# Reordering one pipelined turn and storing each group's rows in two halves

## The chip, the cores and the metric

The kernel runs on one core of a Trainium2 chip. The metric is device time in microseconds (us) of one execution. Five engines work side by side, each in the order of its own program: TensorE (PE in the profile, with its weight loads as PEld), VectorE (DVE), ScalarE (ACT), GpSimd (POOL) and SyncE (SP), which here only issues DMAs. They meet at semaphores: an instruction waits until a counter has reached a value, and whatever stands behind it on its engine waits with it.

## The reference, cut to what matters

A small language-model layer: token embedding from a table that is quantised row by row, a Mamba-2 block (projection, convolution of four taps, state-space product in chunks of 128, gate, RMS norm, output projection) and a mixture of experts with two sets of four experts.

```python
h = tok_ref(x, table)                       # 64 sequences x 128 tokens x 192 values
h = h + attn_ref(layernorm(h), ...)         # zxbcdt = f @ in_proj.T; conv; silu; ssd; y*silu(z); rms; out_proj; + f
h = h + ffn_ref(layernorm(h), ...)          # common experts for all, unique experts for the dropped tokens

# in ffn_ref
route_c = argmax(softmax(h @ Wsc + bsc)); dropped = rank within expert >= capacity
out = common + dropped * unique             # each: gelu(x @ W1[e] + b1[e]) @ W2[e] + b2[e]
```

## The kernel before

The work has two stages. **Stage A** (about the first 775 us) runs everything up to the router over 16 groups of four sequences (512 tokens). **Stage B** gathers the tokens of one expert in tiles of 256, runs the expert and scatters the result.

Stage A is a software pipeline written out by hand: `pipeline(body)` calls each engine's `body` for turns t = 0 to 19, and in turn t five groups are at work at once, g1 = t to g5 = t - 4. g1 is normalised and transposed, g2 = t - 1 is projected and convolved, g3 = t - 2 goes through the state-space product, g4 = t - 3 through the output projection and its residual, g5 = t - 4 through the second norm and the router. The order of the calls at the end of each `body` is the order of the engine's program; nothing is planned by a tool.

What the steps that matter do, by engine:

- **PE.** `project(m)`, m = 0 to 7, makes 128 columns of the projection of g2 each; the pairs (0,1), (2,3), ... share the weight rows 128 to 191, two halves of which lie one above the other in `win_b`, so that `xt_b`, the transposed values 128 to 191, is kept twice, in partitions 0 to 63 and 64 to 127. `cbx(j)` and `y(j)` belong to chunk j of g3, `seg(j)` multiplies `rows_s` by `rows_t` for its decays. `out_product(q)` makes the output projection of two sequences of g4 in `misc`. `to_tp(g1, 1, half)` transposes g1's normalised values into the bank `tp`; for half 1 it writes the 64 rows twice. `step_sums` adds up g2's time steps, `prefixes` the router's counts.
- **ACT.** `decays(j)` is Exp, `silus()` is Silu over all of `xbc` and a third of `zs`, `start(m)` takes `project(m)` out of its bank, `rounded(t + 1)` starts the next group, `from_tp(g1, 1, half)` copies `tp` into `xt_a` and `xt_b`, `sum_rows()` makes `rows_t` and `rows_s` from `step_sums`. Exp and Silu need different tables, so a table load stands before the first of each in a turn.
- **DVE.** `conv(m)` is three multiply-adds for each of five banks, `softplus()` gives the time steps, `residual(q)` adds two sequences of `misc` to `hx` into the left half of `hr`, `pick()` and `places()` route g5, `weights(j)` and `y(j)` serve the state-space product.
- **SP.** Once in a turn it waits for the second norm of g5 and stores that group's rows, 192 residual and 192 normalised values side by side, 768 KB, into `hr_dram`. `hr` has two buffers; `residual(0)` waits for the store of the group two before it (`s_st`).

The ends of the bodies, ACT and PE, before:

```python
silus(); start(6); from_tp(g1, 1, 0); start(7); from_tp(g1, 1, 1); sum_rows()         # ACT
project(6); cbx(3); out_product(1); to_tp(g1, 1, 0); project(7); to_tp(g1, 1, 1)      # PE
y(3); step_sums(); prefixes()
```

`to_tp(g1, 1, 1)` waits until ACT has copied half 0 out of `tp`. `out_product(1)` waits for `residual(0)`, which frees `misc`. `sum_rows` waits for `step_sums`, and `seg(0)` of the next turn for `sum_rows`.

Of the kernel before, what the change touches and what calls it, by code (L numbers as in the profile page):

```python
# [24 lines left out]
P = 128  # L25
SEQS, L = 64, 128
NT = SEQS * L
D = 192
DB = D - P
GS = 4  # L30
# [47 lines left out]
def wait_apart(eng, sem, value, marks):  # L78

    if not (isinstance(value, int) and value <= 0):  # L80
        eng.wait_ge(sem, value)
        if not isinstance(value, int):
            eng.sem_inc(marks, 1)
# [31 lines left out]
def build(nc, A, out):  # L115
    with ExitStack() as ctx:
# [240 lines left out]
        @block.sync  # L357
        def _(sp):
            sp.dma_start(xids[:, :], A["x_t"]).then_inc(s_ids, 16)
            for dst_, src in (  # L360
                (win_a[:, :], A["w_in"][0:P, :]), (win_b[0:DB, :], A["w_in"][P:D, :]), (win_b[DB:P, :], A["w_in"][P:D, :]),
                (cw[:, :, :], A["conv_w"].rearrange("(m p) k -> p m k", p=P)),
                (cb[:, :], A["conv_b"]),
                (nega[:, :], A["a_log"]), (dskip[:, :], A["d_skip"]),
                (nw[:, :], A["norm_w"]), (gate[:, :], A["gate"]),
                (wo[:, :, :], A["w_out"].rearrange("(m p) n -> p m n", p=P)),
                (wr_a[:, :], A["w_route"][0:P, :]), (wr_b[:, :], A["w_route"][P:D, :]),
                (wd_a[:, :], A["w_dt"][0:P, :]), (wd_b[:, :], A["w_dt"][P:D, :]),
                (wq[:, :], A["w_sq"]), (side_c[:, :], A["side_c"]),
                (seg_c[:, :, :], A["seg_c"].rearrange("p (k n) -> p k n", k=2)),  # L370
                (w4[:, :], A["w4"]), (iota[:, :], A["iota"]), (base_e[:, :], A["base_e"]),
            ):
                sp.dma_start(dst_, src).then_inc(s_wa, 16)

            sp.wait_ge(s_const, 1)
            sp.dma_start(list_u.rearrange("(p n) o -> p (n o)", p=P), fill[:, :]).then_inc(s_fill, 16)
            sp.dma_start(hr_dram[NT:NT + P, :], zrow[:, :]).then_inc(s_fill, 16)

            sp.wait_ge(s_xn, 1)
            load_biases(sp, (b1s, b2s), ("b1c", "b2c"), s_wc)  # L380
            for e in range(NE):
                load_expert(sp, e, (w1a, w1b, w2s), ("w1c", "w2c"), s_wc)

            def body(t, g1, g2, g3, g4, g5):
                if g5 is not None:

                    sp.wait_ge(s_xn2, g5 + 1)
                    sp.dma_start(hr_by_seq[:, GS * g5:GS * (g5 + 1), :], hr[:, g5 % 2, :, :]).then_inc(s_st[g5 % 2], 16)
            pipeline(body)

            experts_sp(sp)
# [3 lines left out]
        def _(pool):  # L395
# [160 lines left out]
                    list_dropped(i - LISTING, v, SEQS - sum(LIST_V) * LIST_T)  # L556

            for p in range(2):
                wait_apart(pool, s_st[p], CREDIT + 16 * (NG // 2), marks_pool)
            pool.wait_ge(s_tab, 1)  # L560
            turn(0, 0, 0, body)
            turn(0, 1, 1, body)
# [34 lines left out]
        def _(act):  # L597
# [6 lines left out]
            def rounded(g):  # L604

                act.wait_ge(s_q, g + 1)
                wait(act, s_hx, g)
                for j in range(GS):
                    last = nc.scalar.activation(h0[:, j, :], gath[:, g % 2, j, :], ACT.Identity, bias=magic[:, 0:1],
                                                scale=q1[:, 2, j:j + 1])  # L610
                last.then_inc(s_rd, 1)

            def body(t, g1, g2, g3, g4, g5):
# [91 lines left out]
                def from_tp(g, k, half):  # L705

                    rows = (P, DB)[half]
                    if g is None:
                        return
                    if k == 2:  # L710
                        act.wait_ge(s_tr2, 2 * g + half + 1)
                        wait(act, s_side, side_turns(t))
                        nc.scalar.copy((x2t_a, x2t_b)[half][:, :], tp[0:rows, :]).then_inc(s_x2t, 1)
                    else:
                        act.wait_ge(s_tr1, 2 * g + half + 1)
                        wait(act, s_mm, (XT + ZT) * (g - 1))
                        nc.scalar.copy((xt_a, xt_b)[half][:, g % 2, :], tp[:, :]).then_inc(s_xt, 1)

                def copy_side():

# [43 lines left out]
                decays(3)  # L764
                if t + 1 < NG:
                    rounded(t + 1)

                silus()
                start(6)
                from_tp(g1, 1, 0)  # L770
                start(7)
                from_tp(g1, 1, 1)
                sum_rows()

            rounded(0)
            pipeline(body)
# [47 lines left out]
        def _(pe):  # L824
# [5 lines left out]
            def body(t, g1, g2, g3, g4, g5):  # L830
# [78 lines left out]
                def project(m):  # L909

                    if g2 is None:
                        return
                    p = g2 % 2
                    if m == 0:
                        pe.wait_ge(s_xt, 2 * (g2 + 1))
                    if m < 2:
                        wait(pe, s_zc, ZT * (g2 - 1) + m + 2)
                    elif m - 2 < XT:
                        pe.wait_ge(s_cv, XT * g2 + m - 1)
                    else:  # L920
                        pe.wait_ge(s_zc, ZT * g2 + m - 1 - XT)
                    column = lambda m_: INNER + m_ * P if m_ < XT else (m_ - XT) * P
                    mmul(mm[m % 2][:, :], win_a[:, column(m):column(m) + P], xt_a[:, p, :], start=True, stop=False)  # L923
                    if m % 2 == 1:
                        for n in range(2):
                            r, c0 = slice(n * DB, (n + 1) * DB), column(m - 1 + n)
                            mmul(mm[n][:, :], win_b[r, c0:c0 + P], xt_b[r, p, :], start=False, stop=True).then_inc(s_mm, 1)  # L927
# [15 lines left out]
                def to_tp(g, k, half):  # L943

                    if g is None:
                        return
                    rows, c0 = (P, DB)[half], half * P
                    n = side_turns(t)
                    if half == 0:

                        pe.wait_ge((s_xn, s_xn2)[k - 1], g + 1)
                        if k == 2:
                            wait(pe, s_x2t, CREDIT + 2 * g)
                            wait(pe, s_xt, 2 * cap(t))
                            wait(pe, s_sdc, n)
                        else:
                            wait(pe, s_xt, 2 * g)
                            wait(pe, s_x2t, CREDIT + 2 * (t - 3))
                            if n is not None:
                                pe.wait_ge(s_sdc, n + 1)  # L960
                    else:
                        pe.wait_ge((s_xt, s_x2t)[k - 1], (0, CREDIT)[k - 1] + 2 * g + 1)
                    for j in range(GS):
                        src = xn[:, j, c0:c0 + rows] if k == 1 else hr[:, g % 2, j, D + c0:D + c0 + rows]
                        last = nc.tensor.transpose(tp[0:rows, j * L:(j + 1) * L], src, ident[:, :])  # L965
                        if k == 1 and half == 1:
                            last = mmul(tp[DB:P, j * L:(j + 1) * L], src, ident[:, :], start=True, stop=True)  # L967
                    last.then_inc((s_tr1, s_tr2)[k - 1], 1)

                def prefixes():  # L970
# [38 lines left out]
                cbx(3)  # L1009
                out_product(1)  # L1010
                to_tp(g1, 1, 0)
                project(7)
                to_tp(g1, 1, 1)
                y(3)
                step_sums()
                prefixes()

            pipeline(body)
# [96 lines left out]
        def _(dve):  # L1115
# [54 lines left out]
            def body(t, g1, g2, g3, g4, g5):  # L1170
# [97 lines left out]
                def residual(q):  # L1268
                    if g4 is None:
                        return  # L1270
                    p = g4 % 2
                    if q == 0:
                        dve.wait_ge(s_rs, g4 + 1)
                        dve.wait_ge(s_hx, g4 + 1)

                        wait(dve, s_st[p], CREDIT + 16 * (g4 // 2))
                    dve.wait_ge(s_o, 2 * g4 + q + 1)
                    for j in range(2):
                        last = stt(out=hr[:, p, 2 * q + j, 0:D], in0=misc[:, OUTC + j * D:OUTC + (j + 1) * D],  # L1279
                                   scalar=rs[:, 2 * q + j:2 * q + j + 1], in1=hx[:, g4 % 4, 2 * q + j, :],  # L1280
                                   op0=ALU.mult, op1=ALU.add)
                    last.then_inc(s_h1, 1)
# [71 lines left out]

                weights(2)
                conv(4)
                softplus()
                residual(0)
                y(2)

                weights(3)
                pick()
                residual(1)
                stats2()
                if t + 1 < NG:
                    clip(t + 1)
# [48 lines left out]


            for p in range(2):
                dve.wait_ge(s_st[p], CREDIT + 16 * (NG // 2))
                dve.wait_ge(s_sc[p], FILLED + 64 * (NG // 2))
            dve.sem_inc(s_free, 1)  # L1420

# [230 lines left out]
```

## Time and profile before

| | us |
|---|---|
| median of 3 runs | 1294.04 (1283.04 to 1295.11) |
| the profiled execution, time | 1289.4 |
| its span, first to last instruction | 1287.5 |
| PE busy | 1030.5 (80%) |
| DVE busy | 714.0 (55%) |
| ACT busy | 576.5 (45%) |
| POOL busy | 506.6 (39%) |
| mean granted clock of TensorE | 0.895 |

A busy share is a mean over both stages. A row of a timeline tells when an instruction started, how long it ran, and in brackets how long its engine had stood before it and what ended that. The granted clock is a share of full speed: 1.00 is 2.4 GHz, 0.50 is 1.2 GHz. "issue", and "another core or an unknown queue", name time for which the profile shows nothing that the engine waited for.

### The profile page before, as it was taken

What the parts mean: (1) busy time and instruction counts of PE and PEld (TensorE: products, weight loads), DVE (VectorE), ACT (ScalarE), POOL (GpSimd) and SP (SyncE); (2) the same over time, 40 slices, a digit from 0 to 9 for tenths busy, and PEclk for the clock granted to TensorE, in tenths of its full rate; (3) what the DMA queues carried; (4) which work ended last, traced back from release to release, by engine and by line L of the source; (5) the groups of instructions that cost most, each with busy time, mean ns of one, the idle gap of its engine ahead of it and who ended that gap; (6) DMA issues with size and microseconds to landing.
All of it is one profiled execution on the core that took longest, in us unless ns stands there. A gap on an engine that the chain in (4) does not pass through costs nothing.

```text
span 1287.5 us, 20676 instructions
## 1 busy us (share of the span) xinstructions
PE 1030.5 (80%) x5877; PEld 662.3 (51%) x5878; DVE 714.0 (55%) x2218; ACT 576.5 (45%) x1184; POOL 506.6 (39%) x598
## 2 busy tenths in 40 slices
PE   1678888788788888778889851899988888889985
PEld 0234445355445445444555531667666566667864
DVE  3577888679678888778877623566711111112121
ACT  2366765566556667565755420322223222313330
POOL 5123323441442444233321332133366666664453
PEclk9899998879878998889988765899989899889998
DMA  5400107503522552253111441243211111112220
GB/s 134 135 13 13 37 1 38 38 6 33 38 11 28 38 31 23 23 37 25 16 11 26 25 47 28 53 121 97 82 43 50 49 43 49 40 52 58 60 60 21
DMA packets 49630, 55.76 MB, mean 43 GB/s; under 512 B 23532, under 2 KB 41800, under 8 KB 49556
## 3 DMA queue, kind: packets, MB, share of 16 engines
q1 hardware_dynamic: 28148, 19.60, 16.4%
q0 software_dynamic: 16768, 30.12, 9.9%
q10 hardware_dynamic: 4640, 5.13, 1.4%
q8 instruction: 37, 0.61, 0.2%
q14 instruction: 37, 0.30, 0.1%
HBM read 35.01 MB, written 20.97 MB: 43 GB/s over the span
## 4 chain that ended last, share of the span: by engine, by line
PE 49%; DVE 20%; issue 9%; ACT 9%; another core or an unknown queue 8%; DMA 2%; POOL 1%; DVEq 1%; ACTq 1%; POOLq 0%; SPq 0%
DVE xbc L1231 10%; PE mm L923 7%; PE mm L927 5%; PE mm L1047 4%; PE mm L1043 4%; PE cx L1059 4%; PE misc L938 4%; PE yb L1059 4%; PE sg L1043 3%; PE tp L965 3%; ACT rows_s L661 2%; PE tp L967 2%; PE sg L843 2%; ACT xbc L636 2%
## 5 line engine op out<-in xcount | busy, mean ns | idle before, releaser
L1231 DVE SCALAR_TENSOR_TENSOR xbc<-mm,cw,xbc 128x508 f32<-128x508 f32 (+2 forms) x240 | 175.2, 741 | 54.3 <-ACT xbc L636 46.1
L923 PE MATMUL mm<-xt_a,win_a 128*128 128x512 f32 x256 | 164.0, 728 | 43.3 <-DVE xbc L1231 36.7
L796 ACT ACTIVATE ht<-mm,b1s 128x256 f32<-128x256 f32 x102 | 44.8, 473 | 266.6 <-PE sg L1047 166.4
L453 POOL TENSOR_TENSOR ybuf<-ybuf,zs 128x384 f32<-128x384 f32 x64 | 64.5, 1008 | 202.3 <-DVE ybuf L1264 202.2
L1537 DVE TENSOR_TENSOR osb<-cx,res 128x192 f32<-128x192 f32 x40 | 14.2, 356 | 209.9 <-remote 117.4
L515 POOL DMA_INDIRECT xg<-hr_dram,ids x80 | 78.1, 976 | 116.3 <-DVE res L1527 63.7
L534 POOL DMA_INDIRECT out_dram<-osb,ids_s x80 | 84.1, 1051 | 99.9 <-DVE osb L1537 73.5
L636 ACT ACTIVATE xbc<-mm,cb,cw 128x512 f32<-128x512 f32 x80 | 58.7, 774 | 127.1 <-PE mm L927 106.1
L1043 PE MATMUL mm<-fx_a,w1a_t 128*128 128x256 f32 x240 | 85.8, 441 | 20.3 <-ACT fx_b L785 12.4
L938 PE MATMUL misc<-wo,ybuf 128*128 128x192 f32 x384 | 79.0, 361 | 28.6 <-DVE hr L1279 23.5
L938 PEld LDWEIGHTS misc<-wo,ybuf 128*128 128x128 f32 x384 | 69.4, 209 | 44.3 <-DVE hr L1279 27.3
L1251 DVE SCALAR_TENSOR_TENSOR mix<-dec,cbm 128x768 f32<-128x768 f32 x64 | 78.4, 1225 | 23.2 <-ACT dec L622 23.2
L1047 PE MATMUL mm<-fx_b,w1b_t 64*128 64x256 f32 x240 | 87.6, 446 | 0.0
L1047 PE MATMUL sg<-fx_b,w1b_t 64*128 64x256 f32 x240 | 87.6, 446 | 0.0
L1059 PE MATMUL yb<-w2s,ht 128*128 x408 | 78.8, 339 | 8.8 <-issue 8.7
L923 PEld LDWEIGHTS mm<-xt_a,win_a 128*128 128x128 f32 x256 | 45.4, 221 | 73.3 <-DVE xbc L1231 50.3
L1059 PE MATMUL cx<-w2s,ht 128*128 x408 | 81.3, 349 | 1.1 <-issue 1.0
L477 POOL DMA_INDIRECT list_c<-toki,desti x64 | 64.2, 1003 | 34.3 <-DVE toki L1338 18.6
L927 PE MATMUL mm<-xt_b,win_b 64*128 64x512 f32 x256 | 77.7, 685 | 0.0
L1059 PEld LDWEIGHTS yb<-w2s,ht 128*128 128x128 f32 x408 | 70.7, 198 | 12.0 <-issue 11.9
L1043 PE MATMUL sg<-fx_a,w1a_t 128*128 128x256 f32 x240 | 76.1, 400 | 0.0
L500 POOL DMA_INDIRECT list_u<-tok,slot x64 | 62.7, 980 | 30.2 <-issue 18.9
(232 smaller groups left out, 2166.6 us busy)
## 6 DMA issues: line engine op xcount, KB each, us to landing
hr_dram<-hr SPq DMA_DIRECT2D x16, 768.0 KB, 15.2
w2s<-in_w2c_dram SPq DMA_DIRECT2D x4, 576.0 KB
w2s_u<-in_w2u_dram ACTq DMA_DIRECT2D x4, 576.0 KB
w1a<-in_w1c_dram SPq DMA_DIRECT2D x4, 384.0 KB
w1a_u<-in_w1u_dram ACTq DMA_DIRECT2D x4, 384.0 KB
xg<-hr_dram,ids POOLq DMA_INDIRECT x80
out_dram<-osb,ids_s POOLq DMA_INDIRECT x80
gath<-in_table_dram,gidx POOLq DMA_INDIRECT x64
```

Of the source, the lines that this page charges most:

```text
L453: nc.gpsimd.tensor_tensor(ybuf[:, p, :, js], ybuf[:, p, :, js], zs[:, p, :, js], ALU.mult).then_inc(s_y2, 1)
L515: nc.gpsimd.indirect_dma_start(out=xg[:, v, t, :], out_offset=None, in_=hr_dram[:, :], in_offset=bass.IndirectOffsetOnAxis(ap=ids[:, v, t: ...
L534: nc.gpsimd.indirect_dma_start(out=out_rows, out_offset=bass.IndirectOffsetOnAxis(ap=ids_s[:, v, t:t + 1], axis=0), in_=osb[:, v, t, :], i ...
L636: nc.scalar.activation(xbc[:, p, m, :], mm[m % 2][:, :], ACT.Identity, bias=cb[:, m:m + 1], scale=cw[:, m, TAPS - 1:TAPS]).then_inc(s_ci, 1)
L923: mmul(mm[m % 2][:, :], win_a[:, column(m):column(m) + P], xt_a[:, p, :], start=True, stop=False)
L927: mmul(mm[n][:, :], win_b[r, c0:c0 + P], xt_b[r, p, :], start=False, stop=True).then_inc(s_mm, 1)
L938: last = mmul(misc[:, OUTC + j * D:OUTC + (j + 1) * D], ybuf[:, g4 % 2, c, (2 * q + j) * L:(2 * q + j + 1) * L], wo[:, c, :], start=(c == ...
L1043: mmul(o[n], w1a_t[:, v, (3 * n + c) * P:(3 * n + c + 1) * P], fx_a[:, :], start=True, stop=False)
L1047: last = mmul(o[n], w1b_t[r, v, c * P:(c + 1) * P], fx_b[r, :], start=False, stop=True)
L1059: last = mmul(outp[t][:, 0:D], ht[:, v, k, t * P:(t + 1) * P], w2_[:, ds(e * (FC * D) + k * D, D)], start=(k == 0), stop=(k == FC - 1))
L1231: ins = stt(out=dst_[:, :, back:L], in0=src[:, :, 0:L - back], scalar=cw[:, m, TAPS - 1 - back:TAPS - back], in1=dst_[:, :, back:L], op0=A ...
L1251: stt(out=mix[:, j % 2, :, :], in0=dec[:, j % 2, :, :], scalar=1.0, in1=cbm[:, :].unsqueeze(1).broadcast_to([P, HEADS, P]), op0=ALU.min, o ...
```

## The change

Stage A alone is edited. On DVE each `residual` moves up by one step: 0 ahead of `softplus`, 1 ahead of `pick`. On PE `step_sums` moves from behind `y(3)` to between `to_tp(g1, 1, 0)` and `project(7)`, and the four extra products of each `to_tp(g1, 1, 1)` that wrote its rows a second time are left out; ACT makes the second copy instead, with two copies of 64 partitions for one of 128. `project(0)` waits for `xt_a` alone and `project(1)` for `xt_b`. On ACT `sum_rows` moves from the very end to ahead of `silus`. On SP the store of a group is split: the left (residual) half goes once `residual(1)` has written it, one turn before the right (normalised) half, which goes after the second norm, as the whole did. The waits on `s_st` count two stores for each group.

```diff
--- before.py
+++ after.py
@@ -382,10 +382,10 @@
                 load_expert(sp, e, (w1a, w1b, w2s), ("w1c", "w2c"), s_wc)
 
             def body(t, g1, g2, g3, g4, g5):
-                if g5 is not None:
-
-                    sp.wait_ge(s_xn2, g5 + 1)
-                    sp.dma_start(hr_by_seq[:, GS * g5:GS * (g5 + 1), :], hr[:, g5 % 2, :, :]).then_inc(s_st[g5 % 2], 16)
+                for g, done, half in ((g5, s_xn2, slice(D, 2 * D)), (g4, s_h1, slice(0, D))):
+                    if g is not None:
+                        sp.wait_ge(done, (g + 1) * (1 if g is g5 else 2))
+                        sp.dma_start(hr_by_seq[:, GS * g:GS * (g + 1), half], hr[:, g % 2, :, half]).then_inc(s_st[g % 2], 16)
             pipeline(body)
 
             experts_sp(sp)
@@ -556,7 +556,7 @@
                     list_dropped(i - LISTING, v, SEQS - sum(LIST_V) * LIST_T)
 
             for p in range(2):
-                wait_apart(pool, s_st[p], CREDIT + 16 * (NG // 2), marks_pool)
+                wait_apart(pool, s_st[p], CREDIT + 32 * (NG // 2), marks_pool)
             pool.wait_ge(s_tab, 1)
             turn(0, 0, 0, body)
             turn(0, 1, 1, body)
@@ -714,7 +714,9 @@
                     else:
                         act.wait_ge(s_tr1, 2 * g + half + 1)
                         wait(act, s_mm, (XT + ZT) * (g - 1))
-                        nc.scalar.copy((xt_a, xt_b)[half][:, g % 2, :], tp[:, :]).then_inc(s_xt, 1)
+                        for r in ((0,), (0, DB))[half]:
+                            last = nc.scalar.copy((xt_a, xt_b)[half][r:r + rows, g % 2, :], tp[0:rows, :])
+                        last.then_inc(s_xt, 1)
 
                 def copy_side():
 
@@ -764,13 +766,13 @@
                 decays(3)
                 if t + 1 < NG:
                     rounded(t + 1)
+                sum_rows()
 
                 silus()
                 start(6)
                 from_tp(g1, 1, 0)
                 start(7)
                 from_tp(g1, 1, 1)
-                sum_rows()
 
             rounded(0)
             pipeline(body)
@@ -911,8 +913,8 @@
                     if g2 is None:
                         return
                     p = g2 % 2
-                    if m == 0:
-                        pe.wait_ge(s_xt, 2 * (g2 + 1))
+                    if m < 2:
+                        pe.wait_ge(s_xt, 2 * g2 + 1 + m)
                     if m < 2:
                         wait(pe, s_zc, ZT * (g2 - 1) + m + 2)
                     elif m - 2 < XT:
@@ -963,8 +965,6 @@
                     for j in range(GS):
                         src = xn[:, j, c0:c0 + rows] if k == 1 else hr[:, g % 2, j, D + c0:D + c0 + rows]
                         last = nc.tensor.transpose(tp[0:rows, j * L:(j + 1) * L], src, ident[:, :])
-                        if k == 1 and half == 1:
-                            last = mmul(tp[DB:P, j * L:(j + 1) * L], src, ident[:, :], start=True, stop=True)
                     last.then_inc((s_tr1, s_tr2)[k - 1], 1)
 
                 def prefixes():
@@ -1009,10 +1009,10 @@
                 cbx(3)
                 out_product(1)
                 to_tp(g1, 1, 0)
+                step_sums()
                 project(7)
                 to_tp(g1, 1, 1)
                 y(3)
-                step_sums()
                 prefixes()
 
             pipeline(body)
@@ -1273,7 +1273,7 @@
                         dve.wait_ge(s_rs, g4 + 1)
                         dve.wait_ge(s_hx, g4 + 1)
 
-                        wait(dve, s_st[p], CREDIT + 16 * (g4 // 2))
+                        wait(dve, s_st[p], CREDIT + 32 * (g4 // 2))
                     dve.wait_ge(s_o, 2 * g4 + q + 1)
                     for j in range(2):
                         last = stt(out=hr[:, p, 2 * q + j, 0:D], in0=misc[:, OUTC + j * D:OUTC + (j + 1) * D],
@@ -1354,13 +1354,13 @@
 
                 weights(2)
                 conv(4)
+                residual(0)
                 softplus()
-                residual(0)
                 y(2)
 
                 weights(3)
+                residual(1)
                 pick()
-                residual(1)
                 stats2()
                 if t + 1 < NG:
                     clip(t + 1)
@@ -1415,7 +1415,7 @@
 
 
             for p in range(2):
-                dve.wait_ge(s_st[p], CREDIT + 16 * (NG // 2))
+                dve.wait_ge(s_st[p], CREDIT + 32 * (NG // 2))
                 dve.wait_ge(s_sc[p], FILLED + 64 * (NG // 2))
             dve.sem_inc(s_free, 1)
```

## Rows read from the trace of the kernel before

**Rows 1.** Timeline of turn 10's end: start, us, engine, line, tiles, idle before.
```profile
443.76 1.12 PE L923 MATMUL mm<-xt_a,win_a 128*128 128x512 f32 x2 [1.00 <-DVE xbc L1231]
443.89 1.85 ACT L609 ACTIVATE h<-gath,magic,q 128x192 f32<-128x192 f32 x4
...
444.94 0.49 PE L864 MATMUL cx<-ident,xbc 128*128 128x128 f32 x3
445.77 1.28 ACT L649 ACT_TABLE_LOAD   x1
...
446.33 0.41 DVE L1217 TENSOR_TENSOR drep<-dts,nega 128x12 f32<-128x12 f32 x4
446.66 0.73 DVE L1279 SCALAR_TENSOR_TENSOR hr<-misc,rs,hx 128x192 f32<-128x192 f32 x2
...
447.45 2.22 PE L938 MATMUL misc<-wo,ybuf 128*128 128x192 f32 x12 [2.01 <-DVE hr L1279]
...
449.30 0.61 ACT L651 ACTIVATE zs<-zs 128x512 f32<-128x512 f32 x1
...
449.94 1.02 PE L923 MATMUL mm<-xt_a,win_a 128*128 128x512 f32 x2
...
450.89 1.13 PE L927 MATMUL mm<-xt_b,win_b 64*128 64x512 f32 x4
...
452.54 0.58 ACT L717 COPY xt_a<-tp 128x512 f32<-128x512 f32 x1
...
455.35 0.27 PE L967 MATMUL tp<-ident,xn 128*64 128x128 f32 x1
...
456.20 0.49 PE L853 MATMUL sg<-le,drep 128*128 128x128 f32 x2
...
457.09 2.19 ACT L661 ACTIVATE rows_s<-sg,seg_c 128x128 f32<-128x128 f32 x6
...
457.56 1.10 PE L923 MATMUL mm<-xt_a,win_a 128*128 128x512 f32 x2
...
459.33 0.91 PE L843 MATMUL sg<-rows_s,rows_t 32*128 32x384 f32 x4
```

**Rows 2.** Timeline of turn 11: four plain transposes of 64 rows.
```profile
469.94 0.63 PE L965 MATMUL tp<-ident,hr 128*64 128x128 f32 x4
```

**Rows 3.** Windows, end of conv(4) to next conv(0), turns 3 to 15: busy, clock.
```profile
260.87:286.57 25.70, 22.72 (x94) 12.80 (x90) 16.35 (x74) 14.11 (x25) 10.45 (x13) 0.73 0.01 1
307.29:326.85 19.56, 16.22 (x88) 9.40 (x90) 16.76 (x73) 12.84 (x22) 6.09 (x7) 1.00 0.01 1
...
sum 282.93, PE 242.60 PEld 141.61 DVE 209.78 ACT 178.75 POOL 95.70; mean PE 18.66 PEld 10.89 DVE 16.14 ACT 13.75 POOL 7.36
```

**Rows 4.** Windows, conv(0) to end of conv(4), turns 3 to 15.
```profile
233.16:260.87 27.71, 18.82 (x145) 10.64 (x147) 18.29 (x35) 13.41 (x28) 9.55 (x13) 0.88 0.64 44
...
463.27:483.39 20.12, 16.80 (x147) 9.61 (x146) 18.28 (x35) 13.02 (x27) 10.42 (x13) 1.00 0.90 57
...
549.32:574.39 25.07, 19.64 (x143) 12.29 (x144) 18.29 (x35) 13.56 (x28) 10.43 (x13) 0.86 0.73 48
...
sum 285.14, PE 232.72 PEld 133.77 DVE 238.25 ACT 174.19 POOL 100.55; mean PE 17.90 PEld 10.29 DVE 18.33 ACT 13.40 POOL 7.73
```

**Rows 5.** Windows right behind two long stands of PE: the clock is third from last.
```profile
521.60:528.20 6.60, 6.25 (x13) 2.97 (x14) 3.79 (x8) 2.02 (x6) 2.03 (x2) 0.50 0.24 74
...
569.40:572.50 3.10, 3.10 (x10) 3.10 (x11) 3.03 (x7) 2.93 (x8) 1.96 (x2) 0.50 0.13 42
```

**Rows 6.** The chain in order of time: two pieces without a releaser.
```profile
244.57 7.18 issue
...
515.85 6.02 another core or an unknown queue
```

**Rows 7.** The stores at line 388: issue to landing, min, median, max.
```profile
DMA to landing us min/median/max: 3.5/15.2/17.9
```

**Rows 8.** DMA rate of all queues, 466 to 485 us, in 40 slices of 0.475 us.
```profile
GB/s 0 0 68 365 375 178 10 10 3 3 0 6 3 10 32 13 3 13 23 13 3 13 0 6 13 39 55 71 68 74 84 87 84 147 78 278 256 51 0 0
```

## The prediction

> **What bounds the kernel now.** The page shows no engine full, so I read the chain of waits in order of time next: it changes engine every microsecond or two, and one turn of stage A repeats. I cut each turn at two marks, the end of `conv(4)` (T) and the next `conv(0)`, and read both halves as windows. From T to the next `conv(0)`, the tail, a turn at full clock takes 19.56 us, and the 13 tails of turns 3 to 15 sum to 282.93, mean 21.76; three of them lie near 25.5 at a mean clock of 0.73 [rows 3]. From `conv(0)` to T, the head, a clean turn takes 20.12 us; 13 sum to 285.14, which is 23.6 over 13 clean ones, and four heads of 25.07 to 27.71 hold nearly all of that [rows 4]. So there are two things to explain: what sets the tail, and what lengthens four heads.
>
> The timeline of turn 10 (T = 443.71) answers the first [rows 1]. PE has ended `cbx(3)` at 445.43, stands 2.01 us until `residual(0)`, which sits behind `softplus` on DVE, and starts `out_product(1)` at 447.45. `project(7)` ends at 452.02, ACT's copy into `xt_a` at 453.12, the last transpose at 455.62, and `project(0)` starts at 457.56, `seg(0)` at 459.33 right behind `rows_s` (459.28). ACT has been free since 445.74 and loads its Silu table at once: all of `silus` is over at 449.91, 2.1 us before PE needs ACT. That slack is what the change spends.
>
> The second: seven pieces of the chain, 1.94 to 7.18 us, together 29.1, have no releaser [rows 6], and all lie 7 us or more behind the issue of a store that has not landed. A store takes 3.5 to 17.9 us, median 15.2 [rows 7]; its first 468 KB or so (four slices of 0.475 us at 68 to 375 GB/s) go at once, and then the rate falls to 3 to 32 GB/s for some 9 us [rows 8].
>
> **The change, the tail.** Times from T, turn 10, full clock, all durations from [rows 1] except where named.
>
> PE: `cbx(3)` ends at 1.72. `residual(0)` now runs first on DVE (0.73), so `out_product(1)` starts at 1.75, where it started at 3.74: 2.0 us won. From its start to that of `project(7)` took 2.49 with `to_tp` between, so the moved `step_sums` starts at 4.24. `softplus` then ends at 3.03 + 0.73 = 3.76, early enough. `step_sums` takes 0.45, `project(7)` 2.08, and PE is through at 6.77. `pick` behind `residual(1)` delays only `prefixes`, which needs it 5 us later.
>
> ACT: free at 2.03, it now stands in `sum_rows` for 2.7 us, and `rounded`'s successor `silus`, the two `start`s and both copies are queued behind. From the start of `step_sums` to the end of `rows_s` took 3.08 (456.20 to 459.28), so rows end at 7.32. The table load and both Silus took 4.14 (445.77 to 449.91): 11.46. `start(6)` and the copy into `xt_a` took 1.10 behind the end of `project(7)`: 12.56. Before, the copy ended at 9.41. **This is the new bound**: PE has nothing it may do from 6.77 to 12.56, because `y(3)` and `prefixes` stand behind `to_tp(g1, 1, 1)`.
>
> Then PE: four transposes of 64 rows take 0.63 [rows 2] where eight groups took until 455.62, 2.5 us after the copy; between them and `project(0)` lay 1.94, now less 0.45 for `step_sums`. `project(0)` starts at 14.7 (before 13.85), `seg(0)` 1.77 later at 16.4; from there to `conv(0)` it is 3.94 as before: 20.4. Against 19.56 that is 0.8 slower at full clock, and 1.4 faster than the mean tail of 21.76. The extra ACT copy (two of at most 0.58 for one of 0.58) ends near 14.4, two microseconds before `project(1)` wants it: nothing, while that cover holds. The early wait for `xt_a` alone gives nothing either, since `prefixes` sets `project(0)`.
>
> The clock decides the rest. Every stand of PE of 3 us or more in stage A is followed by 0.50: four such resumptions ran at it for 3.10 to 6.60 us, 4.5 on average [rows 5]. Now every turn has a stand of 5.8. At half speed 4.5 us do the work of 2.2, so 2.2 us a turn is the low price. The high one is 25.70 - 19.56 = 6.1, from the three tails where the half clock began near T + 11.5 and stayed to the end [rows 3]; the work there is the same that PE resumes with here. I take 3.8, between them. The tail is then 24.2, 2.4 more than the mean: times 15 tails (two early ones, without `out_product`, put at the same), **+36 us**; at the ends of the price, +13 and +70.
>
> One rule of the Trainium skill speaks for a larger price. ScalarE: Activation LUTs (What ACT_TABLE_LOAD costs) counts a drain of about 1.38 us beside each load of 1.28; moved onto the path, that would add some 21 us in 15 turns, and the sum would be 1328. The trace agrees on the load and shows no drain: Identity work ends at 445.74, and the load starts at 445.77. I leave it out.
>
> **The change, the store.** Two DMAs of 384 KB for one of 768, with rows of 768 bytes. SP has nothing else queued in stage A, and who waits for them, `residual(0)` two turns on, has a turn to spare: the second issue and wait cost nothing. What a half costs in flight the trace does not show. Below: it fits into the 468 KB that pass at once [rows 8] and lands in under 3.5 us. Above: it takes 17.9 like a whole one [rows 7]. I stand near the lower end, because the first half of the bytes is what passed quickly, but some stores are slow from their first packets. Of the 23.6 us in the heads I take **18** as won; bounds 0 and 23.6.
>
> Sum: 36 - 18 = +18 on the profiled execution's 1289.4 (span 1287.5 and 1.9 around it), 1307. That execution lies 4.6 under the median of the three runs, inside their spread of 12; I say 1308.
>
> **The rivals.**
>
> *The clock holds (faster).* The place is PE's stand before `to_tp(g1, 1, 1)`. If it stays at full speed there, or recovers at once, each tail is 20.4: 13 x 1.4 = 18 us won, and with 18 from the stores 1253. It decides from 2.75 us of clock loss a turn: below that, 13 x (1.4 - loss) plus 18 is a gain. For it: in half of the tails now, stands of 2.0 and 1.16 us cost nothing. Against it: rows 5 without an exception. 0.16.
>
> *The stores stay slow.* The 3.5 us of [rows 7] is the first store, the only one before any router counts were scattered into the lists; the slowness may belong to those small writes, or to the gathers, and not to the store's size. Then the halves stall PE as the whole did: 1289 + 36 = 1325. The skill's Runtime: NRT & Kernel Launch (Instruction fetch mechanics) is on this side: it calls the fetch of instructions mostly hidden, so these stands would not be a fetch held up by a store. 0.22.
>
> *The halves stall twice.* With twice the rows each half is as slow as a whole, and the residual half, leaving near T + 7, meets the tail too: 23.6 more than the last, 1349. Against it: no list write comes just before it. 0.08.
>
> *The change doesn't do what it says.* The residual half could be held by SP's wait for g5; it isn't, since the second norm ends early in the turn and `residual(1)` late. 0.02, within 1%.
>
> **How the numbers follow.** My forecast has 0.52, from 1290 to 1330 by the clock's price (2.2 to 5.3). The range 1256 to 1342 leaves out the lower part of the first rival and most of the double stall, about 2 in 10. About 1% is what a measurement here can tell from no change (1281 to 1307). Faster: the first rival and 0.05 of the forecast, 0.21. Within: 0.27, nearly all forecast. Slower: the rest, 0.52.
>
> **What would show it.** Right: `out_product(1)` near T + 1.8; ACT standing 2 to 3 us before `rows_t`, the table load behind `rows_s`; `xt_a` copied near T + 12.6; PE standing 5 us or more before the plain transposes, and 0.50 behind that. Stores landing in under 6 us, no piece without a releaser above 3 us in the heads. Wrong: a tail under 21 with the clock at 1.00 there; heads still at 25 or more.

## The result and the profile after

The changed kernel takes 1335.35 us (median of 10 runs, 1325.56 to 1341.99), the kernel before 1287.86 (10 runs, 1281.12 to 1299.07): a ratio of 1.0353 [1.0308, 1.0397], so 3.5% slower. The profiled execution took 1342.38, its span is 1340.4 (before 1287.5), its mean granted clock 0.843 (before 0.895). I forecast slower, and too little of it: 1308.

The timeline of turn 12's end in the changed kernel, T = 564.26, answers to [rows 1]:

```profile
564.18 0.73 DVE L1279 SCALAR_TENSOR_TENSOR hr<-misc,rs,hx 128x192 f32<-128x192 f32 x2
...
565.82 2.12 PE L940 MATMUL misc<-wo,ybuf 128*128 128x192 f32 x12
...
568.21 0.39 PE L855 MATMUL sg<-le,drep 128*128 128x128 f32 x2
...
568.64 0.46 ACT L659 ACTIVATE rows_t<-sg,seg_c 128x128 f32<-128x128 f32 x1 [3.06 <-PE sg L855]
...
569.00 2.20 ACT L661 ACTIVATE rows_s<-sg,seg_c 128x128 f32<-128x128 f32 x6
569.39 0.30 PEld L929 LDWEIGHTS mm<-xt_b,win_b 64*128 64x128 f32 x4 [0.76 <-issue]
569.39 1.13 PE L929 MATMUL mm<-xt_b,win_b 64*128 64x512 f32 x4
...
571.21 1.28 ACT L649 ACT_TABLE_LOAD   x1
...
572.50 2.34 ACT L649 ACTIVATE xbc<-xbc 128x2560 f32<-128x2560 f32 x1
...
574.75 0.61 ACT L651 ACTIVATE zs<-zs 128x512 f32<-128x512 f32 x1
...
575.75 0.58 ACT L718 COPY xt_a<-tp 128x512 f32<-128x512 f32 x1
...
576.38 1.06 PE L967 MATMUL tp<-ident,xn 128*64 128x128 f32 x4 [5.86 <-ACT xt_a L718]
577.37 1.15 PEld L876 LDWEIGHTS yb<-mix,xd 128*64 128x64 f32 x12 [0.38 <-issue]
...
581.00 2.05 PE L925 MATMUL mm<-xt_a,win_a 128*128 128x512 f32 x2
...
582.22 1.07 POOL L477 DMA_INDIRECT list_c<-toki,desti  x1 [1.31 <-DVE toki L1338]
...
583.99 0.91 PE L845 MATMUL sg<-rows_s,rows_t 32*128 32x384 f32 x4
```

It reads from top to bottom as the forecast has it. `out_product(1)` starts at T + 1.56, two microseconds sooner than before. ACT then stands 3.06 us for `step_sums`, and the table load and both Silus follow `rows_s`, so that `xt_a` is copied by T + 12.07 and PE, through with `project(7)` at T + 6.26, stands 5.86 us. The view of who waits for that copy says how regular this is:

```profile
who waited for it (us, times):
...
  PE tp L967: 87.0, 15
```

Fifteen stands, 87.0 us, 5.8 each. The windows of the tails (end of `conv(4)` to next `conv(0)`, turns 3 to 15; width, busy times, clock third from last) answer to [rows 3]:

```profile
133.18:154.57 21.39, 15.48 (x70) 8.80 (x72) 14.23 (x57) 13.96 (x24) 7.22 (x10) 0.84 0.08 23
...
564.26:587.92 23.66, 17.75 (x80) 10.98 (x82) 16.34 (x73) 13.59 (x24) 8.22 (x9) 0.78 0.06 18
609.62:636.14 26.52, 20.67 (x86) 11.67 (x84) 16.34 (x75) 14.57 (x26) 9.22 (x11) 0.68 0.06 16
...
sum 327.91, PE 251.43 PEld 147.58 DVE 207.24 ACT 181.54 POOL 115.37; mean PE 19.34 PEld 11.35 DVE 15.94 ACT 13.96 POOL 8.87
```

Two short windows behind the stands of turns 12 and 13, and what followed each, answer to [rows 5]:

```profile
576.38:583.90 7.52, 7.52 (x33) 5.53 (x33) 3.20 (x18) 2.88 (x4) 2.38 (x3) 0.50 0.01 2
583.99:587.92 3.93, 3.93 (x17) 1.32 (x18) 1.81 (x3) 1.68 (x4) 3.30 (x4) 1.00 0.01 0
621.90:628.00 6.10, 6.07 (x28) 4.66 (x29) 3.04 (x18) 2.91 (x4) 1.23 (x2) 0.50 0.01 3
628.00:636.14 8.14, 8.14 (x22) 2.81 (x22) 1.81 (x4) 1.69 (x4) 5.55 (x7) 0.57 0.01 0
```

Behind its stand PE runs at 0.50. In turn 12 full speed is back at 583.99, at `seg(0)`; in turn 13 nearly all of the rest of the tail stays at half, and the tail is 2.9 us longer. The 13 tails fall into these two kinds, five near 23.8 and seven near 26.8, with the first at 21.39.

The windows of the heads (`conv(0)` to the end of `conv(4)`), for [rows 4]:

```profile
345.55:373.16 27.61, 19.67 (x131) 11.37 (x131) 19.87 (x34) 13.09 (x27) 8.32 (x11) 0.75 0.63 31
400.87:420.28 19.41, 16.75 (x147) 9.56 (x147) 18.52 (x35) 14.58 (x31) 6.09 (x7) 1.00 0.63 41
444.20:472.25 28.05, 19.59 (x139) 10.59 (x140) 19.04 (x35) 13.08 (x27) 7.53 (x10) 0.82 0.76 29
...
sum 285.90, PE 238.50 PEld 137.12 DVE 243.74 ACT 177.22 POOL 81.98; mean PE 18.35 PEld 10.55 DVE 18.75 ACT 13.63 POOL 6.31
```

Four heads are still far too long, and the chain shows the same sort of piece in them as [rows 6]:

```profile
213.56 3.08 issue
...
262.43 4.97 another core or an unknown queue
...
358.07 7.23 another core or an unknown queue
...
455.50 6.28 issue
```

So where did 52.9 us of span go? The 13 tails grew by 327.91 - 282.93 = 45.0, the two early ones by 5.0 (19.48 and 20.19 for 16.58 and 18.12). The heads changed by +0.8. The first `conv(0)` starts at 36.03 instead of 41.05, 5.0 won, and what comes behind the last T, all of stage B with it, took 593.0 for 585.7, 7.3 lost. Together 53.1; the heads of turns 1, 2 and 16 give back 0.1, and the rest is rounding.

### The profile page after: what moved, and what is told of

Its sections match the earlier page's. It is cut to its first block, busy times and chain, and to the rows that moved or that the text cites. A ratio compares the mean times of both kernels' runs of the same rounds, so it can differ in the third digit from the quotient of the medians.

```text
span 1340.4 us, 20467 instructions
## 1 busy us (share of the span) xinstructions
PE 1043.2 (78%) x5749; PEld 670.9 (50%) x5750; DVE 717.1 (54%) x2218; ACT 583.9 (44%) x1200; POOL 509.0 (38%) x598
## 4 chain that ended last, share of the span: by engine, by line
PE 52%; DVE 15%; ACT 12%; issue 9%; another core or an unknown queue 8%; DMA 1%; ACTq 1%; POOL 1%; DVEq 1%; SPq 0%; POOLq 0%
PE mm L925 9%; DVE xbc L1231 8%; PE mm L1047 5%; PE mm L1043 5%; PE misc L940 4%; PE mm L929 4%; PE sg L1043 3%; PE yb L1059 3%; PE cx L1059 3%; PE tp L967 3%; PE sg L845 2%; PE yb L876 2%; ACT rows_s L661 2%; PE cx L866 2%
## 5 line engine op out<-in xcount | busy, mean ns | idle before, releaser
L925 PE MATMUL mm<-xt_a,win_a 128*128 128x512 f32 x256 | 180.5, 795 | 44.6 <-DVE xbc L1231 41.0
L967 PE MATMUL tp<-ident,xn 128*128 128x128 f32 (+1 forms) x128 | 27.6, 356 | 115.3 <-ACT xt_a L718 87.0
L1251 DVE SCALAR_TENSOR_TENSOR mix<-dec,cbm 128x768 f32<-128x768 f32 x64 | 84.0, 1312 | 20.3 <-ACT dec L622 20.3
L622 ACT ACTIVATE dec<-sg 128x384 f32<-128x384 f32 x128 | 55.3, 486 | 80.9 <-PE sg L845 80.9
L925 PEld LDWEIGHTS mm<-xt_a,win_a 128*128 128x128 f32 x256 | 49.1, 238 | 75.1 <-DVE xbc L1231 53.5
L967 PEld LDWEIGHTS tp<-ident,xn 128*128 128x128 f32 (+1 forms) x128 | 17.2, 155 | 130.3 <-ACT xt_a L718 99.4
L477 POOL DMA_INDIRECT list_c<-toki,desti x64 | 66.5, 1039 | 40.6 <-DVE toki L1338 24.9
L929 PE MATMUL mm<-xt_b,win_b 64*128 64x512 f32 x256 | 81.3, 715 | 0.0
L1059 PEld LDWEIGHTS cx<-w2s,ht 128*128 128x128 f32 x408 | 73.4, 209 | 5.7 <-issue 5.5
```

Of the source, the lines that this page charges most:

```text
L477: nc.gpsimd.indirect_dma_start(out=list_c[:, :], out_offset=bass.IndirectOffsetOnAxis(ap=desti[:, p, j:j + 1], axis=0), in_=toki[:, p, j:j ...
L1059: last = mmul(outp[t][:, 0:D], ht[:, v, k, t * P:(t + 1) * P], w2_[:, ds(e * (FC * D) + k * D, D)], start=(k == 0), stop=(k == FC - 1))
L1251: stt(out=mix[:, j % 2, :, :], in0=dec[:, j % 2, :, :], scalar=1.0, in1=cbm[:, :].unsqueeze(1).broadcast_to([P, HEADS, P]), op0=ALU.min, o ...
```

## The experiments

Ratios are to the kernel before, run beside each of them on the same chip; its median there was 1279.9 for the first four, 1274.8 for the next four and 1277.4 for the last three. Tails and heads are the sums over turns 3 to 15, as above, each from the one profiled execution of that kernel.

**1. `sum_rows` back at the end, all else as changed.**

```diff
-                sum_rows()
                 silus()
...
                 from_tp(g1, 1, 1)
+                sum_rows()
```

> The changed kernel with sum_rows back at the very end of ACT's turn; step_sums stays early on PE, the residuals stay early on DVE, the stores stay in halves. Theory (ACT's stand in sum_rows and the Silu work queued behind it set the tail): silus runs while PE makes out_product(1), xt_a is copied near T + 7.4, project(0) starts near T + 10, and the tail is then set by DVE (clip until T + 14, y(3), places, weights(0)): about 18 to 19 us at full clock instead of a mean of 25.2 in the changed kernel and 21.8 before. Heads unchanged. Time 1235 to 1260, faster than both. Rival (the doubled copies into xt_b, the early step_sums or the halved stores cost the time): 1320 to 1340.

1256.71 us, 0.983 [0.9763, 0.9897]. One call's place on ACT is worth some 5%: with `sum_rows` back at the end the changed kernel is 1.7% faster than the one before. First the windows of two tails with the sum, then the sum of the heads and the chain in one of them:

```profile
213.34:230.81 17.47, 14.69 (x88) 8.67 (x84) 16.50 (x74) 15.77 (x27) 4.52 (x5) 1.00 0.07 24
...
600.55:618.00 17.45, 14.23 (x78) 8.39 (x78) 16.49 (x74) 14.32 (x24) 4.53 (x5) 0.99 0.08 24
...
sum 224.19, PE 192.22 PEld 113.15 DVE 208.47 ACT 192.14 POOL 60.26; mean PE 14.79 PEld 8.70 DVE 16.04 ACT 14.78 POOL 4.64
```

```profile
sum 321.19, PE 260.54 PEld 148.76 DVE 236.72 ACT 168.04 POOL 133.34; mean PE 20.04 PEld 11.44 DVE 18.21 ACT 12.93 POOL 10.26
```

```profile
193.65 3.69 issue
...
199.49 3.95 issue
```

DVE is busy 16.50 of 17.47: the tail is now bound by it. But the heads, expected unchanged, sum to 321.19, 35 more than in the changed kernel, with pieces without a releaser again. The second of these two begins 14.8 us behind the store issued at 184.7. That store's last packet was written 3.55 us after its issue, but those of its completions that are on record come only at 203.4, as the stand ends. So PE isn't held there by bytes of the store still on their way; the fifth experiment takes the store away altogether.

**2. PE kept at work in the stand.** Ahead of the second transpose, 24 products into columns of a PSUM bank that nobody reads just then.

```diff
                 project(7)
+                if g1 is not None and g2 is not None:
+                    for _ in range(24):
+                        mmul(sg0[:, HPB * P:(HPB + 1) * P], ident[:, :], ident[:, :], start=True, stop=True)
                 to_tp(g1, 1, 1)
```

> The changed kernel with 24 idle products of 128 columns put ahead of to_tp(g1, 1, 1) on PE, into columns of a bank that nobody reads: about 5 us of PE work in the stand of 5.8, the order of everything else as in the changed kernel. Theory (the granted clock after the stand is most of the loss): the clock stays at 1.00 in the tail, which falls from a mean of 25.2 to 20.4 to 21.5; 15 tails give 1265 to 1285. Rival (ACT's chain alone makes the tail long, the clock little of it): 1320 or more. If the products run at half speed and end behind ACT's copy, the tail gets longer still: over 1340.

1246.7 us, 0.9735 [0.9659, 0.981]. Timeline of turn 11's end (T = 509.57; the 24 products are 48 of the trace's instructions), then the window of that tail and the sum:

```profile
515.76 5.62 PE L1016 MATMUL sg<-ident 128*128 128x128 f32 x48
521.69 0.63 PE L967 MATMUL tp<-ident,xn 128*64 128x128 f32 x4 [0.30 <-ACT xt_a L718]
...
524.18 1.10 PE L925 MATMUL mm<-xt_a,win_a 128*128 128x512 f32 x2
```

```profile
509.57:529.70 20.13, 19.78 (x128) 13.95 (x130) 16.64 (x73) 13.29 (x23) 6.49 (x7) 1.00 0.07 21
...
sum 268.04, PE 259.04 PEld 181.64 DVE 210.34 ACT 182.10 POOL 84.64; mean PE 19.93 PEld 13.97 DVE 16.18 ACT 14.01 POOL 6.51
```

The copy into `xt_a` comes as late as before, and no useful work is added; only the clock is 1.00 now. The tails lose 327.91 - 268.04 = 59.9, 4.6 a turn: that is the clock's price in the changed kernel, measured against tails that run at full clock and average 20.6. Against the clean 20.13 shown here, for which I had 20.4, it is 25.2 - 20.1 = 5.1. The time lies below the 1265 to 1285 expected; the heads are 12.6 shorter too (273.31).

**3. The halves alone, in the kernel before.**

```diff
-                    sp.dma_start(hr_by_seq[:, GS * g5:GS * (g5 + 1), :], hr[:, g5 % 2, :, :]).then_inc(s_st[g5 % 2], 16)
+                for g, done, half in ((g5, s_xn2, slice(D, 2 * D)), (g4, s_h1, slice(0, D))):
...
```

> The kernel before with the store in two halves and nothing else. Theory now (the normalised half still leaves while the gathers of the next group run, so the heads keep their stands; the changed kernel's heads sum to what they did before): within 0.5% of before, 1283 to 1293. The forecast's term (halves fit into what passes at once): 1270. Rival (two stalls for one): 1305 or more.

1286.16 us, 1.0043 [0.9996, 1.009]: no difference that this measurement can tell. Tails 265.36, heads 306.77: in its one profile the tails are 17.6 shorter and the heads 21.6 longer than before, which nearly cancels.

**4. The residual half issued first.** The changed kernel with SP's two waits in the other order.

```diff
-                for g, done, half in ((g5, s_xn2, slice(D, 2 * D)), (g4, s_h1, slice(0, D))):
+                for g, done, half in ((g4, s_h1, slice(0, D)), (g5, s_xn2, slice(D, 2 * D))):
```

> The changed kernel with SP's two waits swapped: the residual half of g4 first, near T + 7, and the normalised half of g5 right behind it, some 20 us later than now and clear of the gathers and the list writes. Theory A (a store that meets the gathers holds up PE): every half lands in under 4 us, the stands in the heads go, 18 to 24 us won: 1311 to 1319. Theory B (the gathers or the list writes alone hold up PE, the store only happens to be there): heads unchanged, 1330 to 1340. Theory C (two halves back to back are a whole again): landings over 6 us and a longer tail, over 1340.

1323.18 us, 1.039 [1.0297, 1.0482], the ratio of the changed kernel; the time lies between the ranges of theories A and B. Tails 325.16; the heads are 272.12, 13.8 shorter in the one profile, and the ratio shows none of it. The halves of these turns do land in 2.6 to 3.4 us, as theory A had it, yet PE still stands 3.9, 5.4 and 2.4 us in three heads, 28 us and more behind any store.

**5. The first and the fourth together.**

> sum_rows back at the end of ACT's turn, and the normalised half stored behind the residual half, near T + 7: the two edits that helped alone, together. With the tails of the first of them (17.5, set by DVE) and the heads of the second (272 us for 13, where the first had 321 in its one profile): 1205 to 1225. If the heads' stands have nothing to do with the stores, only with the gathers and list writes, they stay as long as with sum_rows last alone and the time too: 1250 to 1260.

1247.6 us, 0.9785 [0.9704, 0.9867]; tails 227.61, heads 310.98. My 1205 to 1225 is missed. The view of the store's line, then the chain in one head:

```profile
DMA to landing us min/median/max: 2.6/3.4/9.7
```

```profile
193.65 6.99 issue
```

The 9.7 is the last store of the stage; the halves of turns 3 to 15 have landed at most 5.3 us after their issue, and PE still stands 3.3 to 7.0 us in six heads, each time 22 us or more behind the last store. So no store in flight is needed for these stands, and the search went to the other DMAs of a turn.

**6. Without the table's gathers from group 2 on**, in the kernel of the first experiment.

```diff
-                for j in range(GS):
+                for j in range(GS if g < 2 else 0):
...
```

> sum_rows last as before, and the table rows of the groups from 2 on are not gathered: the rows of groups 0 and 1 are used again, so that part of the reference is left out and stage B gets other counts; only the heads of stage A are read. Theory G (the random reads of the table hold up PE): heads near 19.4 each, 252 to 262 for 13, no stand without a releaser over 2 us. Theory L (the 4-byte list writes do): heads keep their stands, 290 to 320 for 13.

A single run: 1258.35 us; tails 229.52, heads 306.06, with PE standing 3.5 to 6.9 us in six heads, in one of them here:

```profile
449.50 6.86 issue
```

The gathers aren't it.

**7. The list writes put off until stage A is over**, in the kernel of the first experiment. Each turn POOL writes 512 token numbers, four bytes each, one by one to their places in `list_c` (four DMAs, the rows at L477 above). Here the places are kept, and all 64 DMAs go at the end.

```diff
-                if g5 is not None:
...
+            for g in range(NG):
+                for j in range(GS):
+                    nc.gpsimd.indirect_dma_start(
...
```

> sum_rows last as before, and the 64 list writes are held back to the end of stage A, so that no list write meets a gather or a store in a head; all of the reference is computed, and the writes at the end cost some 80 us of GpSimd by themselves. Theory L (the 4-byte list writes clog what comes behind them): heads near 19.4 each, 252 to 262 for 13, gathers and normalised halves land fast; time near 1256 - 60 + 80 = 1275. Theory G (the gathers alone): heads 290 to 320 for 13, time near 1335.

A single run: 1280.31 us, since 64 DMAs now stand between the stages (692.2 to 772.9). But stage A is what it was for: the last T is at 620.24 instead of 673.27, none of its heads has a stand of PE of 2 us, and the last packet of every half is written 2.2 to 3.0 us after its issue. The heads are shorter than the 290 to 320 of theory G and still longer than the 252 to 262 of theory L; their clock lies at 0.83 to 0.92. One window and the sum:

```profile
372.81:393.39 20.58, 18.16 (x147) 10.66 (x147) 18.48 (x36) 13.68 (x30) 7.46 (x10) 0.92 0.14 39
...
sum 270.83, PE 243.98 PEld 142.49 DVE 237.31 ACT 175.68 POOL 85.59; mean PE 18.77 PEld 10.96 DVE 18.25 ACT 13.51 POOL 6.58
```

**8. The moves alone, with whole stores.** The changed kernel with SP's store and its counts as before.

> The changed kernel with one whole store for each group, as before: the moves of order alone. Since the halves alone changed nothing (ratio 1.004), the moves carry all of the loss: 1325 to 1340. If halving and moving need each other (halves help only once PE has stood), 1340 to 1360.

1326.86 us, 1.0392 [1.0329, 1.0456]; tails 327.43, heads 277.17. The moves carry the whole loss; with the third experiment, the halves change the time of neither kernel by anything that shows.

**9 and 10. The list writes inside stage A, but elsewhere**, both on the kernel of the first experiment: moved to the next turn in one piece behind `gate_y(2)`, or one DMA behind each of the four `gate_y` of the next turn (the calls of the second):

```diff
+                list_writes(t - 5, (0,))
...
+                list_writes(t - 5, (1,))
...
+                list_writes(t - 5, (2,))
...
+                list_writes(t - 5, (3,))
```

> sum_rows last, and the list writes of a group move from the end of its turn to the middle of the tail of the next one, behind gate_y(2) on GpSimd, where that engine has nothing to do for 5 us. Theory (for some 15 us behind the list writes PE's instructions come late, and how much of that falls into the head decides what it costs): heads near 20.5 each, 262 to 275 for 13 where sum_rows last alone had 321; the tail, set by DVE with some 2 us of PE's time to spare, grows to 18 to 20. Time 1205 to 1235. Rival (the late instructions cost the same wherever they fall): 1250 to 1260.

> As with the list writes in mid turn, but one of the four DMAs behind each gate_y, all over the turn. If the lateness grows faster than the number of writes in flight, four small batches cost little: heads and tails near the clean ones, 1195 to 1220. If each batch holds up PE for its share, as much as at the end of the turn: 1240 to 1260.

In one piece: 1226.05 us, 0.9643 [0.9541, 0.9745], heads 291.04 where I had 262 to 275, PE still standing 8.18 and 7.69 us in two of them. Spread: 1205.84 us, **0.9481 [0.9397, 0.9565]**, the fastest of all, and faster than both kernels of this case. Windows of its tails and heads, the sums:

```profile
sum 224.84, PE 186.79 PEld 109.44 DVE 208.33 ACT 183.65 POOL 82.49; mean PE 14.37 PEld 8.42 DVE 16.03 ACT 14.13 POOL 6.35
```

```profile
sum 272.27, PE 244.19 PEld 142.55 DVE 246.65 ACT 175.93 POOL 130.77; mean PE 18.78 PEld 10.97 DVE 18.97 ACT 13.53 POOL 10.06
```

The tails are those of the first experiment, the heads 48.9 shorter; the medians lie 50.9 apart (by the ratios, 0.983 and 0.9481, some 45). The same bytes go to the same places by four DMAs a turn, one turn later as in the ninth experiment, where two heads stayed long: what differs is where in the turn they go, and that they go apart. GpSimd still issues as many DMAs as before, and DVE still waits for them before it reuses `desti` and `toki`, so neither of these two made the heads long.

**11. The seventh's edit in the kernel before, whole stores.**

> The kernel before, whole stores, with all list writes held back to the end of stage A, where they cost some 80 us by themselves. If the list writes, and not the size of the store, make the stores land late and PE stand: stores land in 3 to 4 us, heads near 19.8, 255 to 262 for 13 (285 before). If a whole store is slow by its size: landings stay near 15 us and the heads near 285.

A single run: 1306.43 us, with some 80 us of list writes between the stages (723.4 to 804.1). The view of the store's line, then a window of the heads and the sum:

```profile
DMA to landing us min/median/max: 3.5/3.5/5.2
```

```profile
434.54:453.94 19.40, 16.75 (x147) 9.56 (x146) 18.51 (x35) 14.57 (x31) 4.44 (x5) 1.00 0.17 56
...
sum 252.75, PE 219.12 PEld 125.48 DVE 238.18 ACT 184.90 POOL 59.03; mean PE 16.86 PEld 9.65 DVE 18.32 ACT 14.22 POOL 4.54
```

A whole store of 768 KB lands in 3.5 us where it took 15.2 [rows 7], and the heads fall from 285.14 [rows 4] to 252.75. The stage's last T comes at 651.3 instead of 701.8. The small writes made the stores slow and the heads long; the store's size did neither.

## Why the prediction was right in sign and wrong in size

**The order of the tail: right.** Forecast and measured, in us from T: `out_product(1)` 1.75 and 1.56, end of `rows_s` 7.32 and 6.94, `silus` over 11.46 and 11.10, `xt_a` 12.56 and 12.07, PE's stand 5.8 and 5.86, the whole tail at full clock 20.4 and 20.13 (experiment 2). That ACT standing in `sum_rows` is the cause is shown by experiment 1, and that the clock behind PE's stand makes a small delay into a large one by experiment 2. With the extra copy I had allowed two of 0.58 with cover; it is 1.17, and over before `project(1)` wants it.

**The clock's price: too small.** The step "I take 3.8, between them" failed. The measured price is 4.6 a turn, or 5.1 counted from a clean tail as I had counted, and it isn't one value: the two kinds of tails lie 23.66 - 20.13 = 3.5 and 26.52 - 20.13 = 6.4 above a clean one, the second just beyond my upper bound of 6.1. The term was +36; the 15 tails give +50.0. My range for it was summed wrongly besides: at 2.2 a turn the sum is 1308 - 15 x 1.6 = 1284, not 1290. I had counted how long a half clock lasted behind earlier stands [rows 5], where four cases ran 4.5 us on average; here it runs 7.5 us or nearly to the tail's end, but for the first of the 13 tails (5.1). Which of the two a turn gets stays open.

**The store: wrong.** The step "Of the 23.6 us in the heads I take 18 as won" failed altogether: the heads moved by +0.8. I saw PE stand while a store was in flight and read the store as the cause. Both were victims of the third thing that was in flight, the list writes just ahead of them (experiments 7, 10 and 11). The residual halves do go quickly, their last packet 2.2 us after the issue, and no list write comes shortly before them (in turn 12 they are issued at 571.29, 29 us behind the last one); the normalised halves, issued some 5 us behind the last list write, take 10 to 15 in the turns that have gathers too. The rival "the stores stay slow" named those writes beside the gathers, and of the two experiment 6 leaves the writes. I gave it 0.22, with the plain evidence on its side: the one quick store of [rows 7] was the only one ahead of any list write. That should have made it the likeliest, and 1325 the forecast; the medians of ten runs lie 47.5 apart.

**What the sum left out.** The pipeline's start is 5.0 us earlier, which I had not considered, and the 7.3 behind the last T I didn't forecast and didn't pursue. The profiled executions of the kernels that keep their list writes in stage A and all their gathers take 574.4 (experiment 10) to 593.0 for that stretch, so 7.3 lies within what it differs by from one to the next. Put right, the sum of the two profiled executions is +50.0 + 0.8 - 5.0 + 7.3 = 53.1 where I had +18.

**The rivals.** *The clock holds* had the right price for its case: with the stand filled, the tail is 20.1. On the chip none of the 13 tails kept a clock above 0.84; and "in half of the tails now" was five of 13 at 1.00. *The halves stall twice*: no stand follows a residual half, other than the one for `xt_a`, in the tails. The Trainium skill, ScalarE: Activation LUTs (What ACT_TABLE_LOAD costs), would have a drain of about 1.38 us beside the load on this path; `rows_s` ends at 571.20, the load starts at 571.21 and the Silu at 572.50 right behind it, so no drain is there, and leaving it out was right.

**What stays open.** How the list writes hold PE. At most of the stands the trace shows no semaphore that PE waits for, so its supply of instructions is a candidate: in experiment 1 a 16 KB packet of an instruction queue took 10.18 us (403.3 to 413.5) where the queue's packets in experiment 7 took 0.9 to 1.4, and two of PE's stands end within 0.2 us of such a packet's landing (251.36 and 467.06). But others end with no such packet near, and in experiment 10, without a stand of 2 us in any head, one took 6.5 us. Nor would PE's supply alone explain the stands in which PE waits for an engine that stands itself. In experiment 9 ("remote": no releaser shown):

```profile
430.87 0.99 PE L971 MATMUL tp<-ident,hr 128*128 128x128 f32 x4
...
440.76 0.86 DVE L1268 SCALAR_TENSOR_TENSOR ybuf<-xbc,dskip,yb 128x128 f32<-128x128 f32 x3 [10.53 <-remote]
440.83 0.58 ACT L718 COPY x2t_a<-tp 128x512 f32<-128x512 f32 x1 [10.97 <-remote]
...
441.47 1.06 PE L971 MATMUL tp<-ident,hr 128*64 128x128 f32 x4 [7.69 <-ACT x2t_a L718]
```

By the trace PE's transposes end at 431.86, but ACT, which copies them out, goes on 9.0 us later, within 0.1 us of DVE, and PE waits behind ACT. So signals between the engines that come late are another candidate. Neither is shown. Nor do I know why four heads in thirteen are hit, or why the first experiment's shorter tails made more heads long; that there the list writes fall closer to PE's busy part is argued only.

## What to carry to other kernels

Before giving a stand to a transfer that happens to be in flight, list every DMA that is in flight with it, and ask which of them was missing in the one instance that went well. When a move puts a new wait on a chain, cost it at both clock levels: here the delay itself was 0.6 us a turn (20.13 for 19.56) and the half clock behind it 4.6, and idle products that kept TensorE at work bought that back. A call's place in an engine's order can be worth more than all the work that the edit saves, so try each move alone.

## What the runs showed of the hardware

- Scattered four-byte writes to HBM are dear to their neighbours. Four DMAs of 128 such writes, back to back, raised a 768 KB store from 3.5 us to a median of 15.2 and went with stands of PE of 2 to 8 us; one DMA at a time, spread over a turn, they cost the heads nearly nothing (272.27 against 270.83 without any). The Trainium skill, DMA: Bandwidth & Descriptors (Back-pressure in remote DMA), says for transfers between cores that stalled writes hold up the other queues of the same DMA engine; that a store on another queue was slow here beside plain writes to HBM would fit, but no run shows the mechanism.
- Half clock behind a stand of 5.8 us lasted 7.5 us or more in 12 of 13 tails, 5.1 in the other, and cost 4.6 us of a turn of 47; keeping PE at work with products that nobody reads won 6% of the whole kernel (1.0353 to 0.9735), shorter heads included.
